# GpSimd's first multiply behind VectorE's additions, and the magnitudes of h behind the third running sum

**Trace summary.** The page is one execution under the profiler, slowest core; times in us unless marked ns, Lnnn a source line. Parts: engine busy times, 40 slices in busy tenths (PEclk is TensorE's granted clock), DMA queues, the critical chain, the costliest instruction groups (busy, mean ns, idle before and its releaser), DMA issues.

```text
span 3080.7 us, 38570 instructions; the slowest of 8 cores (3071.8 to 3080.7 us)
## 1 busy us (share of the span) xinstructions
PE 2604.9 (85%) x12124; PEld 1240.1 (40%) x12132; DVE 2026.0 (66%) x2908; ACT 1359.0 (44%) x1266; POOL 817.9 (27%) x708
## 2 busy tenths in 40 slices
PE   4344434279999999999999999999979799999998
PEld 2233323234444444444444444444434344444443
DVE  4655565566677666768888888888878626547212
ACT  2655656655444444446666566666450110300302
POOL 1121111023333334334444444444410000000000
PEclk9667766689999999999999999999999899999999
DMA  8988888987656566556777777777687487676754
GB/s 275 317 279 265 265 281 272 316 258 231 195 191 204 189 197 200 188 180 178 220 221 221 220 221 220 221 221 220 184 291 222 143 269 236 218 244 202 236 152 157
DMA packets 176427, 694.83 MB, mean 226 GB/s; under 512 B 15202, under 2 KB 72802, under 8 KB 117858
## 3 DMA queue, kind: packets, MB, share of 16 engines
q1 hardware_dynamic: 89716, 530.87, 52.5%
q0 software_dynamic: 86512, 161.50, 20.3%
HBM read 595.84 MB, written 96.47 MB: 225 GB/s over the span
## 4 chain that ended last, share of the span: by engine, by line
PE 73%; DVE 12%; issue 6%; DMA 6%; POOL 2%; ACT 1%; DVEq 0%; SPq 0%; POOLq 0%; ACTq 0%
PE ps L1359 44%; PE ps L1414 22%; DMA RNG<-w2sp 3%; PE ps L1252 2%; DMA RNG<-wgv 2%; PE ps L1234 2%; PE ps L1221 2%; PE ps L1266 1%; DVE AFR L607 1%; DVE E L556 1%; DMA RNG<-hsp 1%; DVE E L773 1%; POOL E L384 1%; DVE AFR L545 1%; DVE AFR L519 1%
## 5 line engine op out<-in xcount | busy, mean ns | idle before, releaser
L1359 PE MATMUL ps<-AFR,E 128*128 128x512 f16 x7168 | 1554.8, 379 | 48.6 <-DVE E L773 40.8
L1359 PEld LDWEIGHTS ps<-AFR,E 128*128 128x128 f16 x7168 | 699.1, 98 | 902.7 <-issue 67.6
L1414 PE MATMUL ps<-RNG,AFR 128*128 128x512 fp8e4 x3584 | 782.3, 381 | 30.1 <-DMA RNG<-w2sp 17.3
L1414 PEld LDWEIGHTS ps<-RNG,AFR 128*128 128x128 f16 x3584 | 351.2, 98 | 460.6 <-issue 45.1
L375 POOL TENSOR_TENSOR E<-E 128x512 f32<-128x512 f32 x128 | 190.6, 1489 | 703.4 <-DVE E L795 703.4
L1021 ACT ACTIVATE RNG<-RNG 128x2048 f32<-128x2048 f32 x128 | 243.3, 1901 | 103.0 <-DMA RNG<-wgv 102.8
L1140 ACT ACTIVATE E<-E 128x2048 f32<-128x2048 f32 x14 | 26.7, 1910 | 548.7 <-DVE E L893 548.1
L1096 ACT ACTIVATE RNG<-RNG,cols 128x2048 f32<-128x2048 f32 x128 | 266.7, 2085 | 1.8 <-DVE cols L650 1.8
L1266 PE MATMUL ps<-c_id,AFR 128*128 128x128 f32 x256 | 62.1, 424 | 208.7 <-ACT AFR L1086 171.2
L1103 ACT ACTIVATE RNG<-RNG,cols 128x2048 f32<-128x2048 f32 x64 | 134.1, 2095 | 201.2 <-DMA RNG<-wo 201.2
L381 POOL TENSOR_TENSOR E<-E 128x512 bf16<-128x512 f32 x128 | 173.3, 1354 | 134.8 <-ACT E L1129 134.8
(11 more groups left out here) (218 smaller groups left out, 2688.6 us busy)
## 6 DMA issues: line engine op xcount, KB each, us to landing
RNG<-wgv SPq DMA_DIRECT2D x256, 1024.0 KB, 9.4
RNG<-wo SPq DMA_DIRECT2D x128, 1024.0 KB, 7.1
RNG<-w2sp SPq DMA_DIRECT2D x224, 512.0 KB, 4.4
hsp<-E POOLq DMA_DIRECT2D x128, 256.0 KB, 3.5
w2sp<-RNG POOLq DMA_DIRECT2D x64, 448.0 KB, 5.8
RNG<-hsp POOLq DMA_DIRECT2D x53, 512.0 KB, 5.7
E<-x2sp POOLq DMA_DIRECT2D x8, 2048.0 KB, 13.7
out<-E POOLq DMA_DIRECT2D x7, 2048.0 KB, 11.5
```

Source lines behind the costliest of these rows:

```text
L1359: ins = t.matmul(bank((5 * n + bk) % 8), f[:, fw * 1024 + a * 128:fw * 1024 + (a + 1) * 128], aslot(p, sa)[:, a * 512:(a + 1) * 512], star ...
L1414: ins = t.matmul(bank(hb + 2 * tt + ds), op[:, kt * 256 + tt * 128:kt * 256 + (tt + 1) * 128], WR[n % 4][:, jj * 1024 + ds * 512:jj * 1024 ...
```

**Timings so far.**

| | before |
|---|---|
| median of 3 runs (lowest, highest) | 3085.77 us (3083.17, 3168.58) |
| profiled execution: its own time, and its span | 3082.32 us, 3080.7 us |
| PE (TensorE) busy | 2604.9 us (85%) |
| DVE (VectorE) busy | 2026.0 us (66%) |
| ACT (ScalarE) busy | 1359.0 us (44%) |
| POOL (GpSimd) busy | 817.9 us (27%) |
| L1359, the loop's matmuls, in all: busy, idle before | 1554.8 us, 48.6 us, of it 40.8 for L773 |
| L375 POOL, C21 times row scale: mean | 1489 ns |
| L1129 ACT, Silu of C21: mean | 630 ns |
| L381 POOL, second half of h: mean | 1354 ns |

**Reference program.**

```python
x = _layernorm(x + lru(x))               # complex diagonal recurrence, state 256, plus D * x
h = _rmsnorm(x, norm_w)
gv = act_quant(h) @ weight_quant(w_gv).T # 2048 -> 2 * 8192, weights -1, 0, 1 times one scale
value, gate = jnp.split(gv, 2, axis=-1)
h = value * jax.nn.silu(gate)
h = act_quant(h) @ weight_quant(w_out).T # 8192 -> 2048, one scale per row of h
x = _layernorm(x + h)
```

**Modification.** In each group GpSimd waits, before it multiplies C21 by the value's row scale (L375), until VectorE has done the four `combine` additions for the next unit (groups with p = 1) and the last addition of this group's `out_weights` (where the group has one). In VectorE's program `magnitude` and `peak` of the group before, which stood behind the first and the second running sum, now stand behind the third (C22); the C22 addition gets a wait for the second half of the h before (`s_h2`), which reads C22, since the magnitudes no longer stand ahead of it.

```diff
--- before.py
+++ after.py
@@ -372,6 +372,10 @@
                             g.wait_ge(s_pe, 14 * (UNITS - 1))
                             pieces(0, 2, 5)
                         g.wait_ge(s_c21, n + 1)
+                        if p and u + 1 < UNITS:
+                            g.wait_ge(s_tf, 4 * u + 8)
+                        for i in items[0:1] if p == 0 else items[1:]:
+                            g.wait_ge(s_ot, 4 * i + 4)
                         g.tensor_tensor(C21, C21, DQREP[:, p * 1024 + 512:p * 1024 + 1024], OP.mult).then_inc(s_g2, 1)
                         g.wait_ge(s_si2, n + 1)
                         g.wait_ge(s_c22, n + 1)
@@ -759,18 +763,19 @@
                     v.wait_ge(s_pe, 7 * n + 2)
                     v.wait_ge(s_r1, n + 1)
                     v.tensor_tensor(RU[n % 2], RU[n % 2], bk(1), OP.add).then_inc(s_u2, 1)
-                    if n:
-                        magnitude(n - 1)
                     v.wait_ge(s_pe, 7 * n + 3)
                     v.wait_ge(s_u2, n + 1)
                     if n:
                         v.wait_ge(s_c21, n)
                     v.tensor_tensor(U3, RU[n % 2], bk(2), OP.add).then_inc(s_u3, 1)
-                    if n:
-                        peak(n - 1)
                     v.wait_ge(s_pe, 7 * n + 4)
                     v.wait_ge(s_u3, n + 1)
+                    if n:
+                        v.wait_ge(s_h2, n)
                     v.tensor_tensor(C22, U3, bk(3), OP.add).then_inc(s_c22, 1)
+                    if n:
+                        magnitude(n - 1)
+                        peak(n - 1)
                     if u + 1 < UNITS:
                         signs(2 * u + 2 + p)
                         if p:
```

**After the run.** Slower: a run takes 1.2% more time than it did.

| | before | after |
|---|---|---|
| undisturbed executions | 3080.76 to 3085.77 us | 3120.55 and 3123.26 us |
| ratio, with its 95% interval | | 1.0118 (1.007 to 1.0167) |
| profiled execution: its own time, and its span | 3082.32, 3080.7 us | 3123.26, 3121.6 us |
| DVE busy | 2026.0 us | 1948.6 us |
| the loop's matmuls: idle before them | 48.6 us | 79.0 us |

The kernel became about 37 us slower, which is clear of the noise and less than 2%, and VectorE was busy for 77 us less.

A forecast was written before the change was run, and what follows sets the result against it. VectorE was taken to set the pace in the `out_weights` stage. Per unit, 6.1 us added against 5.1 removed gave +1.0 us, +32 us over 32 units: 3118 us, range 3080 to 3145.

The forecast's parts named there:

- The effect sits only in the stage with `out_weights`: Loop stage where `out_weights` runs, 57 groups in 730 us: change acts there; new waits fall into VectorE's slack in the stage before.
- Two collisions and a wait are removed: VectorE, per unit of two groups: collisions with L375, some 2.6 us, and the magnitude's wait for h, 2.5 us, go; together 5.1.
- The chain from the end of `out_weights` to h: GpSimd and ScalarE, from L701's end: L375 1.27, Silu 0.63, L381 and L384 1.27 each, hand-overs some 0.8; 5.2 us.
- VectorE fills 2.4 us of that with four additions: VectorE during the chain to h: four starts 0.6 us apart, then about 2.8 us idle per group, 5.7 per unit.
- the sum: Stage with `out_weights`, per unit: 6.1 us added against 5.1 removed, net +1.0 us; +32 us over 32 units.
- The magnitude directly before its maximum: VectorE, each group: the magnitude standing directly before its maximum costs 0.2 us more.
- The weights' ring agrees: Quantized weights' store leaves about 6 us after L701, before 3.7; the load behind has under half a microsecond to spare.
- The strongest way to the other side: Stage with `out_weights`: VectorE's work shrinks, h chain hides behind TensorE's products, TensorE bounds; 37 us go, 3048 us.

**Why the prediction was right, and where its steps were not.**

The main cause: GpSimd's wait for the last addition of `out_weights` puts the whole chain of h (the product of C21 with the row scale, its Silu on ScalarE, the two products that give h) behind VectorE's work instead of beside it, and VectorE then has too little to do until h is there. With that wait alone taken out, and the magnitudes left in their new place, the kernel took 0.9913 of the time before; with it 1.0118. That is some 2% of the time for one semaphore wait.

- *The effect sits only in the stage with `out_weights`.* Right in the main. In the stage before it TensorE is busy for 200.0 of 200 us with and without the change. The period of one unit in the stage went from 25.67 to 26.72 us; over 32 units that is 34 us of the roughly 37 that the whole kernel lost. Where the two stages meet, some 4 us more were lost on the slowest core, whose granted clock was 0.97 there instead of 1.00, and 1.4 us on the cores whose clock stayed at 1.00. The forecast was +1.0 us per unit and +32 us.
- *Two collisions and a wait are removed, 5.1 us per unit.* Right. VectorE's first addition of `out_weights` fell from 1.308 to 0.425 us and its last combination from 1.520 to 0.692; that is 2 x 0.88 + 0.83 = 2.6 us. The magnitude's wait for h fell from 71.5 us in 57 groups to 5.0 in 58. It was won, and it was less than what was paid.
- *The chain from the end of `out_weights` to h takes 5.2 us.* Right in length: 5.5 us in one group of the trace and 5.2 in the next.
- *VectorE fills 2.4 us of that with four additions, 0.6 us apart, and then idles.* This step failed, in the place of the wait and in its split. VectorE waits 2.13 us per group ahead of the first running sum, in the middle of the four additions, for ScalarE's copy out of PSUM, which stands behind the Silu of C21 in ScalarE's program; before the magnitude it waits 0.09. The prediction followed the data to h and left out that an engine works through its program in order. And the second and third running sum, once next to each other, each wait 0.18 us for the one before and start 0.86 us apart instead of 0.60. In all VectorE idles 2.6 us per group there, of it 2.2 for other engines; the forecast was 2.8.
- *Why the sum held all the same.* In part by luck: the way through the copy and the way through h are nearly equally long. With the copy taken ahead of the Silu the wait went to the third running sum (1.70 us per group) and to the magnitude (0.68), and the kernel took 1.0114 of the time before, the same as with the whole change. So the magnitude starts when h is there either way, and how VectorE's time until then splits into work and idle does not set the period.
- *The magnitude directly before its maximum costs 0.2 us more per group.* Right: the maximum now waits 0.11 us and no longer starts 0.08 us before the end of what stands ahead of it.
- *The weights' ring agrees.* The store of the quantized weights did leave 6.6 us after the last addition had ended (forecast 6, before 3.7), but VectorE's clip of the loaded weights did not wait for ScalarE in that stage. The ring came to its new period without setting it; as a second argument for the size it proved nothing. It does begin to bind at a faster pace: with the wait for `out_weights` taken out, the clip waited 15.8 us in 59 groups.
- *The strongest way to the other side: the chain hides behind TensorE's products, 3048 us.* It did not come to be with the waits in place. Nearly half of its 37 us is in the change, though: with the magnitudes moved and no new wait at GpSimd the kernel took 0.9946 of the time before (some 17 us less), 25.02 us per unit. It did not reach the pace at which TensorE is the limit (24.17 us per unit while w_out is only summed), as VectorE's own work then fills the unit.

The two halves of the change don't add. The order alone gave -0.65 us per unit; the waits alone, with the magnitudes in their old places, gave +2.87 us (ratio 1.0313, the slowest of all kernels run, although no addition of VectorE collided in it); together they give +1.05. The later magnitude is what keeps the loss small: it lets VectorE do four additions within the chain instead of two.

On the collisions the Trainium skill, "SBUF — State Buffer", section "Who interferes with whom", says that a VectorE instruction with two inputs in SBUF contends with a GpSimd instruction that reads SBUF, and that whichever issues first holds the shared ports for the whole of it. The trace agrees: before, an addition of 0.42 us that began 0.55 us after GpSimd's multiply ended 0.28 us after it, and the running sums with one input in PSUM took 0.68 us whether GpSimd worked or not. GpSimd's multiply was slower there too: 1.57 us on average in this stage, and 1.26 after the change, when it no longer started beside VectorE's work in SBUF.

**What to carry to other kernels.**

To keep two engines off each other by making one wait costs the latency of everything behind the waiting engine; count the chain from the new wait back to the engine that one wanted to relieve, take off what that engine can do in the meantime, and compare the rest with what goes away. Here 2.6 us of idle and some 0.5 us of smaller terms per group stood against 1.3 us of collision and 1.25 us of an older wait, 0.5 us more than they removed. Look for work that can be put between first: the same kernel with only the reordering was faster than before. And a large wait named by the profile need not be the pace: when the copy that 2.13 us per group were booked to came early, the same time was waited for two instructions further on.

**What the runs showed of the hardware.**

GpSimd's issue of the store of the quantized weights takes 0.96 us in the kernel before and 1.70 us on average after the change, though it is the same instruction. In the kernel after it falls on `signs`, the first instruction on the next weights (issue begun at 1813.96 us, `signs` from 1814.02 to 1815.24); before, it ended just ahead of it. With GpSimd's waits alone, where it ends ahead of `signs` again, it is back at 0.96.

In the kernel with the magnitudes moved and no new wait both directions occur. In one group `signs` begins 0.58 us into the issue, and it is `signs` that takes longer, 1.44 us instead of 1.22:

```profile
1803.15 0.96 POOL L359 DMA_DIRECT2D w2sp<-RNG  x1
1803.73 1.44 DVE L663 TENSOR_SCALAR E<-RNG 128x2048 f16<-128x2048 f32 x1
```

In the next group it begins 0.27 us into the issue: now `signs` takes 1.22 us and the issue 1.98. The traces of all six kernels (slowest cores) have the same pattern. Where `signs` began up to 0.28 us into the issue, it took 1.22 us and the issue ended about 0.48 us after it. Where it began 0.32 to 0.74 us into the issue, the issue took 0.96 us and `signs` ended about 2.01 us after the issue's start, as if it could not run until 0.79 us into it (2.01 less 1.22, an estimate). Where it began later than that, neither was longer. So one of the two waits for the other as a whole, and the turning point lies about 0.3 us into the issue.

The Trainium skill, "SBUF — State Buffer", section "SBUF: two separate sides", says that descriptors of a DMA issued by GpSimd can't be written while VectorE runs an instruction in a mode with two ports. The lengthened issues agree with it, if `signs` runs in such a mode; no run here shows its mode.
